# VectorE's copy goes between the two maxima, the turns run two steps behind, and the first feed-forward tile's four heads are issued together

## What was changed

VectorE copies the second half of the transposed probabilities between the two maxima. The layernorm statistics of x1, the second layernorm, the turn and its copy come one step earlier for each pair; ScalarE's copy of the turned rows moves to the head of its step. The statistics of pairs 2, 3 and 4 of x move into step 0, behind the first maxima, and GpSimd takes their roots pair by pair. The gathers start one step earlier. Behind the loop the order of up units, turns, skip and attention is another, and the first eight up units alternate between two PSUM banks. Two warm-up matmuls before the first scores become one, and four are added behind the third pair's keys and values.

```diff
...
-        UNIT_BANKS = [n % 2 if n < 6 else (2, 0, 1)[n % 3] for n in range(2 * TILES)]
+        UNIT_BANKS = [n % 2 if n < 8 else (2, 0, 1)[(n - 8) % 3] for n in range(2 * TILES)]
         def wide_of(n):
             return wide[UNIT_BANKS[n]]
...
             def step(i):
                 normalise(i, 0)
+                if i == 0:
+                    rstd_1(2, 3)
                 layernorm_1(i + 2)
                 normalise(i, 1)
-                if has(i - 2):
-                    rstd_2(i - 2, i - 1)
-                    layernorm_2(i - 2)
-                if has(i + 3) and i % 2 == 1:
+                if has(i - 1):
+                    rstd_2(i - 1, i)
+                    layernorm_2(i - 1)
+                if i == 0:
+                    rstd_1(3, 4)
+                elif has(i + 3) and i % 2 == 1:
                     rstd_1(i + 3, i + 5)
-                if 12 <= i < 12 + NT:
-                    gather(0, i - 12)
+                if 11 <= i < 11 + NT:
+                    gather(0, i - 11)
             rstd_1(0, 1)
             layernorm_1(0)
             rstd_1(1, 2)
             layernorm_1(1)
-            rstd_1(2, 4)
-            for i in range(PAIRS + 2):
+            for i in range(PAIRS):
                 step(i)
-            for t in range(NT):
-                gather(1, t)
+            gather(1, 0)
+            gather(1, 1)
+            step(PAIRS)
+            gather(1, 2)
+            gather(1, 3)
             scatter(0)
             scatter(1)
             for t in range(NT):
...
                 skip(i - 1)
                 keys_values(i + 2)
                 attention(i - 1)
-                turn(i - 3)
+                turn(i - 2)
             warm(2)
             pe.wait_ge(s_wkq_sb, 2)
             pe.wait_ge(s_ctx[0], 16)
             keys(0).then_inc(s_kq0, 1)
-            warm(2)
+            warm(1)
             scores(0)
             pe.wait_ge(s_kq0_sb, 1)
...
             values(0)
             keys_values(1)
             keys_values(2)
+            warm(4)
             for i in range(1, PAIRS):
                 step(i)
             z = PAIRS - 1
             probs_transposes(z, 0)
+            skip(z)
+            probs_transposes(z, 1)
             up_unit(0)
-            probs_transposes(z, 1)
-            skip(z)
-            turn(z - 2)
             up_unit(1)
             attention(z)
             up_unit(2)
+            up_unit(3)
             turn(z - 1)
             down_tile(0)
-            up_unit(3)
             up_unit(4)
+            up_unit(5)
             turn(z)
             down_tile(1)
-            up_unit(5)
             for k in range(3, TILES):
                 up_unit(2 * k)
                 up_unit(2 * k + 1)
...
                     act.activation(kqv[q % 3][:, :], kqv_bank[:, 0:2 * P], ACT.Copy).then_inc(s_kqv_sb, 1)
             def step(i):
+                store_turned(act, copy, i - 3)
                 store_pt(act, copy, i - 1, 0)
-                store_turned(act, copy, i - 4)
                 store_kqv(i + 1)
                 exps(i, 0)
                 exps(i, 1)
...
             store_kqv(0)
             for i in range(PAIRS):
                 step(i)
-            store_turned(act, copy, PAIRS - 4)
+            store_turned(act, copy, PAIRS - 3)
             for n in range(2 * TILES):
                 act.wait_ge(s_upmm, n + 1)
...
             def step(i):
                 maximum(i, 0)
+                store_pt(dve, dve.tensor_copy, i - 1, 1)
                 maximum(i, 1)
-                store_pt(dve, dve.tensor_copy, i - 1, 1)
+                if i == 0:
+                    x_stats(2)
                 inverse(i, 0)
-                x1_stats(i - 2)
+                x_stats(i + 3 if i == 0 else i + 4)
                 residual(i - 1)
                 inverse(i, 1)
-                x1_aggregate(i - 2)
-                x_stats(i + 4)
+                x1_stats(i - 1)
+                if i == 0:
+                    x_stats(4)
+                x1_aggregate(i - 1)
                 if i == 5:
                     indices()
                 if i == 6:
...
             x_stats(0)
             weights()
             x_stats(1)
-            x_stats(2)
-            x_stats(3)
             for i in range(PAIRS):
                 step(i)
             z = PAIRS - 1
             store_pt(dve, dve.tensor_copy, z, 0)
             store_pt(dve, dve.tensor_copy, z, 1)
-            x1_stats(z - 1)
-            x1_aggregate(z - 1)
-            store_turned(dve, dve.tensor_copy, z - 2)
             residual(z)
             x1_stats(z)
             x1_aggregate(z)
```

## The program it belongs to

```python
def xattn(pcd_up, pcd_down, Wq, Wk, Wv, Wskip):
    q = einsum('oc,bcn->bon', Wq, pcd_up)
    k = einsum('oc,bcm->bom', Wk, pcd_down)
    v = einsum('oc,bcm->bom', Wv, pcd_down)
    attention = softmax(einsum('bcn,bcm->bnm', q, k) / sqrt(64), axis=-1)
    return einsum('oc,bcn->bon', Wskip, pcd_up) + einsum('bnm,bcm->bcn', attention, v)

def ffn(x, up, down, perm):
    t = x.reshape(2048, 512)[:, perm].reshape(2048, 16, 32)
    t = gelu(einsum('bhd,hdm->bhm', t, up), approximate=False)
    t = einsum('bhm,hmd->bhd', t, down).reshape(2048, 512)
    return t[:, argsort(perm)]

x = x + tanh(g_xattn[0]) * xattn(layernorm(x), ctx, Wq, Wk, Wv, Wskip)
x = x + tanh(g_ffn[0]) * ffn(layernorm(x), up, down, perm)
```

## Baseline

| | |
|---|---|
| median of 3 runs | 155.61 us (155.43 to 155.72) |
| profiled execution, its own time | 155.03 us |
| its span | 152.7 us |
| busy PE / ACT / POOL / DVE | 134.3 / 106.8 / 107.4 / 87.2 us |
| exponentials L539, of one (128x128), x128 | 377 ns |
| normalise L291, of one, x32 | 1,039 ns |
| maximum L598, of one, x32 | 685 ns |
| Gelu L573, of one, x32 | 1,022 ns |
| chain that ended last: PE, DVE, issue, DMA, POOL | 63%, 12%, 9%, 6%, 4% |

### One profiled run, no edit

How to read it: one execution, slowest core, us unless ns; L and a number is a source line. 1 busy time by engine, 2 the same in 40 slices (tenths; PEclk the granted TensorE clock), 3 DMA queues, 4 the chain that set the end, 5 groups by cost and what they waited for, 6 DMA issues and landing times.

```text
span 152.7 us, 3012 instructions
## 1 busy us (share of the span) xinstructions
PE 134.3 (88%) x948; PEld 76.9 (50%) x948; DVE 87.2 (57%) x189; ACT 106.8 (70%) x339; POOL 107.4 (70%) x176
## 2 busy tenths in 40 slices
PE   6970899899999999999999998989999999999720
PEld 5850756557757757757757755745332222222100
DVE  1625248686688886686786584585753333233310
ACT  3216375778788788788788788778446889888900
POOL 2444536879969969969969999979487317777760
PEclk9999569999999999999999999999999999999985
DMA  4499495002342242242242278989889966896551
GB/s 122 150 242 319 149 344 216 6 0 56 89 137 59 78 137 69 75 137 65 77 137 67 71 189 297 296 242 331 272 271 241 383 240 176 266 355 252 206 206 54
DMA packets 26926, 27.03 MB, mean 177 GB/s; under 512 B 3552, under 2 KB 22176, under 8 KB 26400
## 3 DMA queue, kind: packets, MB, share of 16 engines
q1 hardware_dynamic: 23536, 14.16, 31.3%
q0 software_dynamic: 3008, 12.58, 24.0%
q10 hardware_dynamic: 368, 0.12, 0.3%
HBM read 14.27 MB, written 12.58 MB: 176 GB/s over the span
## 4 chain that ended last, share of the span: by engine, by line
PE 63%; DVE 12%; issue 9%; DMA 6%; POOL 4%; ACTq 2%; ACT 1%; SPq 1%; POOLq 0%
PE wide L447 12%; PE wide L366 11%; PE wide L408 11%; PE wide L421 10%; PE wide L463 10%; PE wide L377 6%; DVE neg_max L598 6%; DVE probs_t L189 5%; DMA x_all<-in_x 3%; DMA wvs_raw<-in_wvs_in 2%; PE wide L400 2%; POOL pn L291 2%; ACT hidden L573 1%; ACTq L45 1%; POOL rstd L255 1%
## 5 line engine op out<-in xcount | busy, mean ns | idle before, releaser
L539 ACT ACTIVATE probs<-wide,neg_max 128x128 f32<-128x128 f32 x128 | 45.0, 377 | 6.8 <-DVE neg_max L598 6.3
L291 POOL TENSOR_TENSOR pn<-probs,inv_sum 128x512 f32<-128x512 f32 x32 | 33.3, 1039 | 15.5 <-DVE inv_sum L604 15.4
L573 ACT ACTIVATE hidden<-wide 128x1024 f32<-128x1024 f32 x32 | 31.1, 1022 | 8.6 <-PE wide L447 7.8
L598 DVE TENSOR_REDUCE neg_max<-wide 128x4 f32<-128x512 f32 x32 | 20.6, 685 | 14.6 <-PE wide L366 14.3
L539 ACT ACTIVATION_READ_ACCUMULATOR probs<-wide,neg_max 128x1 f32 x128 | 27.5, 215 | 0.0
L377 PE MATMUL wide<-ident,pn 128*128 128x128 f32 x128 | 21.2, 290 | 5.0 <-POOL pn L291 5.0
L636 DVE TENSOR_TENSOR ffn_in<-wide,ffn_in 128x512 f32<-128x512 f32 x16 | 11.1, 691 | 21.3 <-PE wide L463 21.3
L447 PE MATMUL wide<-ffn_in,up_sb 32*128 32x512 f32 x128 | 21.2, 638 | 0.0
L408 PE MATMUL wide<-probs_t,kqv 128*64 128x512 f32 x64 | 17.3, 612 | 3.3 <-DVE probs_t L189 3.2
L366 PE MATMUL wide<-kqv,xn 64*128 64x128 f32 x256 | 20.1, 300 | 0.0
L377 PEld LDWEIGHTS wide<-ident,pn 128*128 128x128 f32 x128 | 14.6, 145 | 9.7 <-POOL pn L291 8.0
(11 more groups left out here) (50 smaller groups left out, 167.8 us busy)
## 6 DMA issues: line engine op xcount, KB each, us to landing
scratch<-turned SPq DMA_DIRECT2D x32, 256.0 KB, 2.8
x_all<-in_x SPq DMA_DIRECT2D x2, 1024.0 KB, 9.7
x_all<-in_x SPq DMA_DIRECT2D x4, 256.0 KB, 3.3
x_all<-in_x SPq DMA_DIRECT2D x2, 512.0 KB, 7.4
ctx_all<-in_ctx SPq DMA_DIRECT2D x1, 512.0 KB, 6.9
ctx_all<-in_ctx SPq DMA_DIRECT2D x2, 128.0 KB, 2.8
ctx_all<-in_ctx SPq DMA_DIRECT2D x1, 256.0 KB, 7.1
up_sb<-in_up SPq DMA_DIRECT2D x1, 256.0 KB, 7.4
```

What stands on the lines that cost most here:

```text
L291: pool.tensor_tensor(pn[q % 2][b][:, :, :], probs[q % 2][b][:, :, :], inv_sum[:, q, b, :].unsqueeze(2).to_broadcast([P, NT, M]), ALU.mult) ...
L539: last = act.activation(probs[q % 2][b][:, t, :], score_bank[b][:, t * M:(t + 1) * M], ACT.Exp, bias=neg_max[:, q, b, t:t + 1], accum_out= ...
L573: act.activation(hidden[n % 4][:, :, :], wide_of(n)[:, :, :], ACT.Gelu).then_inc(s_gelu, 1)
L598: dve.tensor_reduce(neg_max[:, q, b, :], score_bank[b].rearrange("n (t m) -> n t m", t=NT), AX.X, ALU.max, negate=True).then_inc(s_max, 1)
```

## On the chip

The kernel now needs 5.1% less time.

The changed kernel takes 149.0 us (median of 4 runs, 146.62 to 149.55) beside 155.52 us for the kernel before (155.24 to 155.72), a ratio of 0.958. Of fast runs alone, those within 1.5% of the fastest of their kernel (two of the four of the changed one), the ratio is 0.9493, with a 95% interval from 0.9381 to 0.9604. The kernel before is no steadier: in the 18 runs beside the experiments it took 153.71 to 156.89 us, and no trace of those is at hand. The profiled execution took 149.55 us, one of the longer ones, and its span is 147.7 us against 152.7.

A forecast was written before the change was run, and what follows sets the result against it. The prediction took chains of waits in three stretches (start, loop, behind the loop) to bound the kernel. Its terms summed to 10.0 us, to 145.6; with part lost to loads and waits, 146.5 us was likeliest, range 144.2 to 150.0.

The forecast's parts named there:

- four terms: Gains counted for the whole kernel: 4.3 us at the start, 3.5 in the loop, 0.3 at the last step, 1.9 behind it.
- The start, counted as 4.3 us: Start, up to the third scores: step 0 begins 3.3 us earlier and TensorE leaves its lower clock; 4.3 us in all.
- the load of pair 4 would hold up step 1: Start: pair 4's statistics now stand ahead of step 1's maxima and wait for a later load; no separate size given.
- should not any more: Start: TensorE, at a mean clock of 0.75 from 14.6 to 28 us after waiting, should no longer work so slowly.
- The loop, counted as 12 steps of 0.29 us, 3.5 us: Loop: the copy moves 0.68 us up, the attention starts sooner, and a step takes 5.42 us instead of 5.71.
- The gap at TensorE: Loop: TensorE's 0.35 us between the values' issue and the attention closes, leaving about 5.36 us of its own work.
- the next limit: Loop: GpSimd's two normalisations and a layernorm hand over the second half about 0.15 us late for the shorter step.
- The last step, counted as 0.3 us: Last step of the loop: a gain of 0.3 us, counted beside the twelve steps of 0.29 us.
- Behind the loop, counted as 1.9 us: Behind the loop: pairing up units and one turn (1.02 us) fewer would give 3 us, of which 1.9 was counted.
- The two reservations: Behind the loop: the second up unit waits for VectorE's last copy, the fourth for a Gelu (1.02 us).
- nothing changes from the third down product on: End of the kernel, from the third down product: no change in time.
- The opposite case: Late pair 4 load, turn's copy delaying attentions, TensorE slow at start: steps 0.1 us longer, 157 us; chance of slower 0.03.

## Afterwards

### Why the prediction was right in its direction and too large in its sum

The kernel went from 155.52 to 149.0 us, 6.5 us less. The forecast was 146.5 us, from four terms of which the two largest were too large. What made the kernel faster is the sum of three gains: 1.9 us at the start, where the row maxima no longer wait behind the load of the fourth pair; 0.24 us in each of nine loop steps and 0.6 in the last step, by the place of one copy; and 1.8 us behind the loop, where four heads go together and one turn fewer (1.02 us) is left. Against that 1.4 us were lost in the loop to gathers put into a full step of GpSimd. In the profiled spans (152.7 and 147.7 us) this is 1.9 + 0.8 + 0.6 + 1.8 - 0.1. The copy's place, the gathers and the heads were each put back alone; the statistics at the start were not, so the cause of the 1.9 us is read from the traces.

- **The start, counted as 4.3 us, measured 1.9.** That the maxima could start 3.3 us earlier was right: 12.14 us before, 8.87 after. That the load of pair 4 would hold up step 1 was not: its statistics at 14.48 us waited for nothing (in two executions of edited kernels at the higher clock they waited 0.41 and 0.57 us, and the maxima behind them still began within 0.1 us of the end of the scores). The step that failed is that TensorE, which before the change worked at a granted clock of 0.50 from 15.7 to 21 us after a wait of 4.27 us, "should not any more" be at the lower clock. The wait is gone, but in the profiled execution 16 score matmuls took 2.08 us instead of 1.16 until about 17 us, and TensorE was busy for 9.34 of the 10.30 us from 6.7 to 17, where an execution at the higher clock had it busy for 7.39. In an execution of the kernel with one more warm-up matmul, where they took 1.16 us, the scores of step 3 started at 24.58 us, 4.6 us before those of the kernel before (29.16), and the span was 145.1 instead of 147.6 us. So the start gained 4.6 us, near the 4.3 counted, in the execution at 2.4 GHz, and 1.9 in the one at 1.2 GHz. The kernel's runs lie between 146.6 and 149.6 us, which fits the two, though its own short runs were not traced. The order of ScalarE's work at the start is not by itself the reason: with the first exponentials moved 1.8 us forward, at the lower clock, the scores of step 1 started at 15.31 us beside 15.39, as TensorE was then held by the four added warm-up matmuls (1.91 us). A run without these was not made. The Trainium skill ("TensorE: Matmul & The Clock Gate", Part 1, "What's actually happening") says that how many matmuls run at the lower clock differs from one execution of a kernel to the next. The runs agree: the same program up to the first scores gave 2.08 us in one execution and 1.16 in another.
- **The loop, counted as 12 steps of 0.29 us, 3.5 us, measured 0.8.** The mechanism was right: the attention waited for VectorE's copy. With the copy put back behind both maxima, alone, the steps went from 5.47 to 5.71 us and the kernel lost 2.4 us, counted from the third scores on. The size was a little off. The gap at TensorE was read as 0.35 us; what closed is 0.25, since the attention starts 0.32 us after the values now and 0.57 before. The row of the attention shows 0.19 us idle; 0.35 is the idle time ahead of its weight load. TensorE is busy for 23.00 of 23.00 us in the middle of the loop, so nothing more was to be had there. GpSimd was named as the next limit, worth 0.06 us a step; steps of 5.45 and 5.50 us alternate, the longer where GpSimd also takes roots, so it costs about 0.05 in every second one. The page of after puts 44% of the chain on GpSimd, which is true of the chain and still says little: TensorE, beside it, has no idle time.
- **What the forecast left out: the gathers.** They start one step earlier, in step 11, where GpSimd also takes the roots of pairs 14 and 15. That step grew to 6.90 us, the next two to 5.82 and 5.79, and so the loop kept 0.8 us of its 2.2. With the gathers alone moved back by one step the long step went back to 5.51 us and the kernel was 1.3 us shorter, counted from the third scores on (124.7 us beside 126.0). GpSimd's timeline before the change had shown 1.26 us idle in one step and 0.25 in the next; a gather of 1.2 us fits the first kind alone.
- **The last step, counted as 0.3 us, measured 0.6**, from its scores to its turn. TensorE had waited 0.63 us there for the same copy, as no keys and values are left to fill the time, and waits no more; with the copy put back alone, the 0.63 us and the old 4.26 us from scores to turn were there again.
- **Behind the loop, counted as 1.9 us, measured 1.8.** The two reservations were right: the first pair of up units waits for VectorE's last copy and takes 2.00 us, the second 1.23, and only the third costs 1.07, hardly more than one unit. With the heads taken apart again, alone, the stretch grew by 2.4 us, to 16.0, as an odd unit then waits 1.11 us for a Gelu and runs alone. That is longer than before the change (15.5), with a turn fewer, so something else that changed costs time in this order. The alternation between two banks is the likely one, as that unit's bank is freed one Gelu later than before; the banks alone were not put back, and the pairing and the turn are not priced apart from them. The Trainium skill ("TensorE: Matmul & The Clock Gate", Part 3, "The mechanism") has matmuls in different row groups of the array overlap; the traces agree, two units in 1.07 us where one alone took 1.06.
- **That nothing changes from the third down product on was right:** 35.3 us before and 35.4 after.
- The range, 144.2 to 150.0 us, holds the median. The opposite case, with the turn's copy on ScalarE holding up the attention, did not occur: in the step at 52 us TensorE passes from the values to the attention without a wait.

### What to carry to other kernels

When a copy is on the path between two engines and its neighbour on its own engine is not, exchange them, and count the gain as the consumer's gap, not as the copy's shift. An engine that is idle every second step has room only in that step: before moving work by one step, list what else the engine does in the step that receives it. Once a wait for a load at the start is taken out, TensorE's clock there may be on the path, and two executions of nearly the same program can lie 2.5 us apart; read the clock from the duration of a known group of matmuls, and compare kernels from a landmark behind that stretch.

### What the runs showed of the hardware

The granted clock can read 1.00 while matmuls are as slow as at 0.50: in the changed kernel it is 1.00 from 6.7 to 17 us, where 16 score matmuls take 2.08 us, and likewise in the execution where they take 1.16. Before the change it was 0.50 from 15.7 to 21 us, after TensorE had been idle for 4.27 us, and there the same matmuls took 2.08 us. The two starts part at the first scores, near 6.7 us: the warm-up matmuls before them take 2.50 us for ten in both executions. Four warm-up matmuls (eight instructions) put in to keep TensorE busy took 1.06 us at the higher clock, in a stretch in which TensorE then still waited 1.06 us, and 1.91 at the lower, where they held up the first transposes by 1.8 us in the run with the earlier exponentials; in the changed kernel, where TensorE was busy for 9.34 of the 10.30 us up to 17 us, the matmuls stayed at the slower rate to about there all the same.
